# A four-layer graph network on one core: the order of work in its prologue

**Profile.** How to read it: one execution, slowest core, us unless ns; L and a number is a source line. 1 busy time by engine, 2 the same in 40 slices (tenths; PEclk the granted TensorE clock), 3 DMA queues, 4 the chain that set the end, 5 groups by cost and what they waited for, 6 DMA issues and landing times.

```text
span 2817.3 us, 32362 instructions
## 1 busy us (share of the span) xinstructions
PE 2010.1 (71%) x10926; PEld 1295.5 (46%) x10926; DVE 1620.7 (58%) x2929; ACT 540.8 (19%) x1100; POOL 1526.0 (54%) x1487
## 2 busy tenths in 40 slices
PE   3988555556771999863899999988999516546565
PEld 2544233344331878431344444434888305434354
DVE  7791376664336778225677777757021645656654
ACT  1333123332213534220000000011001101011010
POOL 0005787777776433137777777720001777777763
PEclk9999755556885999986999999999999657777787
DMA  3223646665445989236777777743333334444452
GB/s 116 113 102 109 222 131 173 164 162 163 150 133 130 326 285 333 102 131 207 218 227 224 223 224 225 224 103 117 104 101 105 96 104 142 132 148 133 143 128 86
DMA packets 245587, 454.97 MB, mean 161 GB/s; under 512 B 118029, under 2 KB 148245, under 8 KB 238642
## 3 DMA queue, kind: packets, MB, share of 16 engines
q0 software_dynamic: 88016, 283.11, 33.8%
q1 hardware_dynamic: 63646, 111.60, 11.5%
q10 hardware_dynamic: 93764, 58.28, 6.9%
HBM read 358.46 MB, written 94.48 MB: 161 GB/s over the span
## 4 chain that ended last, share of the span: by engine, by line
PE 31%; POOL 9%; DVE 5%; DMA 5%; issue 4%; DVEq 1%; ACT 0%; SPq 0%; POOLq 0%; ACTq 0%
PE ps_o L1370 14%; POOL G L786 9%; PE ps_o L1418 5%; DMA G<-table,idx 4%; PE ps_T L1350 3%; PE ps_T L1353 3%; PE ps_T L1418 2%; DVE acc L1751 2%; DVE H L2171 1%; PE ps_T L1495 1%; PE ps_o L1495 1%; DVE acc L1757 1%; DMA G<-table_hp,idx 1%; DVE acc L1787 1%; PE ps_m L1454 1%
## 5 line engine op out<-in xcount | busy, mean ns | idle before, releaser
L786 POOL DMA_INDIRECT G<-table,idx x832 | 849.7, 1021 | 258.6 <-issue 211.4
L1757 DVE TENSOR_TENSOR acc<-acc,G 128x256 f32 (+1 forms) x832 | 465.5, 560 | 305.0 <-DMA G<-table,idx 170.4
L786 POOL DMA_INDIRECT G<-table_hp,idx x416 | 441.8, 1062 | 167.8 <-issue 80.4
L1370 PE MATMUL ps_o<-x,wreg 128*128 128x512 bf16 x1875 | 410.0, 380 | 4.0 <-DVE x L2030 4.0
L1751 DVE SCALAR_TENSOR_TENSOR acc<-G,wt,acc 128x256 f32 x416 | 201.6, 485 | 216.1 <-DMA G<-table,idx 150.7
L1370 PEld LDWEIGHTS ps_o<-x,wreg 128*128 128x128 bf16 x1875 | 183.8, 98 | 234.1 <-issue 14.3
L1418 PE MATMUL ps_o<-acc,G 128*128 128x256 bf16 x1700 | 265.5, 274 | 0.0
L718 POOL DMA_INDIRECT table<-H,node_of x25 | 24.0, 961 | 316.9 <-ACT H L1117 316.6
L1197 PE MATMUL ps_o<-wreg,tile_T 128*128 128x512 f32 x400 | 179.9, 603 | 0.0
L1246 PE MATMUL ps_o<-wreg 128*128 128x100 bf16 x588 | 117.8, 370 | 87.0 <-DVE wreg L1863 87.0
L1418 PEld LDWEIGHTS ps_o<-acc,G 128*128 128x128 bf16 x1700 | 167.3, 98 | 20.4
(11 more groups left out here) (295 smaller groups left out, 2977.5 us busy)
## 6 DMA issues: line engine op xcount, KB each, us to landing
table<-G ACTq DMA_DIRECT2D x25, 1024.0 KB, 3.9
wreg<-adj_ranked SPq DMA_DIRECT2D x63, 384.0 KB, 4.5
G<-table,idx POOLq DMA_INDIRECT x832, 2.8
adj<-wreg ACTq DMA_DIRECT2D x13, 800.0 KB, 5.4
adj_ranked<-G SPq DMA_DIRECT2D x25, 416.0 KB, 7.6
G<-adj_ranked SPq DMA_DIRECT2D x25, 416.0 KB, 3.1
wreg<-adj_ranked SPq DMA_DIRECT2D x25, 416.0 KB, 4.8
adj<-acc ACTq DMA_DIRECT2D x12, 800.0 KB, 5.9
```

What stands on the lines that cost most here:

```text
L786: po.indirect_dma_start(out=gathered(width, h, u), out_offset=None, in_=table, in_offset=bass.IndirectOffsetOnAxis(ap=idx[:, kind, r:r + 1 ...
L1370: mm = pe.matmul(sum_bank(j, t)[:, :], piece_of(m, n, z - a)[:, b, (t - a) * P:(t - a + 1) * P], set_part(SETS[j][n - 1 - b], k), start=b ...
L1757: return ve.tensor_tensor(view[:, t, :], view[:, t, :], row, ALU.max if kind == "max" else ALU.add)
```

**Timings so far.**

| | before |
|---|---|
| time, median of 3 runs | 2822.4 us (2816.23 to 2823.47) |
| the profiled execution, its span | 2819.32 us, 2817.3 us |
| TensorE, VectorE, ScalarE, GpSimd busy | 71%, 58%, 19%, 54% of the span |
| VectorE, 34 to 100 us (one-hots) | 65.14 us busy of 66 |
| TensorE, 100 to 327 us | 187.5 us busy of 227, granted clock 0.96 to 1.00 |
| VectorE idle ahead of the layer norm, for the load of x | 8.46 us |
| scatters of node records, GpSimd | 25, mean 966 ns |
| first group of gathers | 416 of 832 gathers of 256 columns, mean 1021 ns |

**Reference program.**

```python
h = jnp.maximum(_layernorm(x, axis=-1), 0.0)
hx = jnp.einsum('ni,rio->rno', h, weight)        # 8 relations
agg = jax.ops.segment_sum(hx[edge_type, src], dst, num_segments=num_nodes)
x = x + agg * 0.5 ** 0.5 + h_bias + (h @ loop_weight) * 0.5 ** 0.5
# then, with other weights on the same edges:
#   L1: SAGE mean, pool (segment_max), gcn, mean, and a linear layer
#   L2: relu(segment_sum(edge_weight * (h @ W)[src], dst))
#   L3: relu(normalised segment_sum of h[src] and of edge_attr, @ W, + bias)
```

**Change tried.** Six things, all in or just behind the prologue. ScalarE norms tile t + 1 (`go_in`) and turns it (`turned0`) a tile further ahead of its use. The first one-hot is made ahead of the layer norm. TensorE's second count of a tile, and behind the last one the carry and the columns, go between the chunks of a tile's multiplication. Each node tile's rank is cast to an integer as soon as it is found and its record scattered then; every second time a tile of x's rows is scattered as well, and the first 18 of these 25 stand ahead of the windows. x is read back behind the slots instead of ahead of them. The first layer's bias is no longer added to x in the third round; the sums begin as bias / 0.5 ** 0.5 instead of zero.

```diff
--- before.py
+++ after.py
@@ -352,7 +352,7 @@
         f_bcol = stats[:, 0:4, 0:4]
 
         ld = sems("ld", "edges x zero_x w0 loopw zero order x2 l3")
-        pr = sems("pr", "const hot hist sums carry key turned pos placed nodes norm flat biased norm_in")
+        pr = sems("pr", "const hot hist sums carry key turned pos placed nodes norm flat x_rows norm_in")
         win_in = [sem(f"win_in{i}") for i in range(TI)]
         spb = sems("spb", "run dve window stored")
         ea = sems("ea", "in0 in1 step sum dve load window")
@@ -394,6 +394,7 @@
         TURNS = -(-len(STEPS) // 4) + 1
         assert TURNS <= RI
         CHUNKS = 16
+        X_EARLY = 18
         EACH = E // CHUNKS
         assert E % CHUNKS == 0 and UPPER + 2 * EACH <= T * HID
 
@@ -671,10 +672,20 @@
             po.affine_select(out=upper, in_=upper, compare_op=ALU.is_gt, fill=0.0,
                              base=0, pattern=[[1, T]], channel_multiplier=-1).then_inc(pr["const"], 1)
 
-            po.wait_ge(pr["pos"], 1)
+            def x_rows(t):
+
+                po.wait_ge(L["t0"]["kept"], t + 1)
+                po.indirect_dma_start(out=table_x[:, :], out_offset=bass.IndirectOffsetOnAxis(ap=pos_i[:, t:t + 1], axis=0),
+                                      in_=x[:, t, :], in_offset=None).then_inc(pr["x_rows"], 16)
+
             for t in range(T):
+                po.wait_ge(pr["pos"], t + 1)
                 po.indirect_dma_start(out=node_rec[:, :], out_offset=bass.IndirectOffsetOnAxis(ap=pos_i[:, t:t + 1], axis=0),
                                       in_=node_rec_s[:, t, :], in_offset=None).then_inc(pr["placed"], 16)
+                if t % 2:
+                    x_rows(t // 2)
+            for t in range(T // 2, X_EARLY):
+                x_rows(t)
             po.wait_ge(pr["nodes"], 1)
 
             po.wait_ge(ld["zero"], 16 * 9)
@@ -686,10 +697,8 @@
                                       in_offset=bass.IndirectOffsetOnAxis(ap=win_at[:, t:t + 1], axis=1))\
                     .then_inc(win_in[t // UN], 16)
 
-            for t in range(T):
-                po.wait_ge(L["t0"]["kept"], t + 1)
-                po.indirect_dma_start(out=table_x[:, :], out_offset=bass.IndirectOffsetOnAxis(ap=pos_i[:, t:t + 1], axis=0),
-                                      in_=x[:, t, :], in_offset=None).then_inc(pr["placed"], 16)
+            for t in range(X_EARLY, T):
+                x_rows(t)
             po.wait_ge(pr["flat"], TI)
 
 
@@ -907,33 +916,35 @@
 
             def first_tiles(t):
 
-                go_in(t, 0, 1)
                 turned0(t, 0, 1)
+                if isinstance(t, int) and t == UN - 1:
+                    go_in(UN, 1)
+                else:
+                    go_in(t + 1, 0, 1)
                 rows_out(t, 0, t)
-            loop(act, UN, first_tiles)
-
-            def next_in(t, s):
-                go_in(t, s)
-                turned0(t, s)
+            go_in(0, 0, 1)
+            loop(act, UN, first_tiles, tail=1)
 
             def pair_out(k):
+                last = isinstance(k, int) and k == (T - UN) // 2 - 1
                 for u in range(2):
                     t = k * 2 + u + UN
-                    if not (isinstance(k, int) and k == (T - UN) // 2 - 1 and u):
-                        next_in(t + 1, u)
+                    if not (last and u):
+                        turned0(t + 1, u)
+                    if not last:
+                        go_in(t + 2, 1 - u)
                     rows_out(t, 1 - u, k + UN * u)
-            next_in(UN, 1)
+            turned0(UN, 1)
+            go_in(UN + 1, 0)
             loop(act, (T - UN) // 2, pair_out, tail=1)
-
-
-            act.wait_ge(pr["placed"], 32 * T)
-            act.dma_start(x[:, :, :], table_x[:, :].rearrange("(t p) f -> p t f", p=P)).then_inc(ld["x2"], 16)
 
 
             act.wait_ge(ld["order"], 96)
             for q in range(4):
                 act.dma_start(slots_p[32 * q:32 * q + 32, :], slots_dram[:, :].rearrange("(n q) f -> q n f", q=4)[q])\
                     .then_inc(ld["order"], 16)
+            act.wait_ge(pr["x_rows"], 16 * T)
+            act.dma_start(x[:, :, :], table_x[:, :].rearrange("(t p) f -> p t f", p=P)).then_inc(ld["x2"], 16)
 
 
             done = 0
@@ -956,7 +967,7 @@
                     act.dma_start(adj[hb][:, at:at + P].rearrange("(h l) c -> l h c", l=P), adj_tile[b])\
                         .then_inc(ab[f"stored{b}"], 16)
 
-            act.wait_ge(pr["biased"], 1)
+            act.wait_ge(acc_done, GB)
             act.wait_ge(ld["zero"], 16 * 9)
             act.dma_start(f_wfc, wfc_in.rearrange("(k p) n -> p k n", p=P)).then_inc(fo["right"], 16)
             for a, v in enumerate((b1_in, b2_in, b3_in, b4_in)):
@@ -1189,7 +1200,9 @@
                 w(pe, S["lhs"], t + 1 - ago)
                 turn(S, t, s, [P] * KD)
 
-            def multiply0(t, s):
+            def multiply0(t, s, beside={}):
+                if isinstance(t, int) and t == 0:
+                    pe.wait_ge(ld["loopw"], 1)
                 pe.wait_ge(S["lhs"], t + 1)
                 for c in range(4):
                     w(pe, S["out"], (t - 1) * 4 + c + 1)
@@ -1197,29 +1210,33 @@
                         mm = pe.matmul(ps_o[c][:, :], tile_T[:, s, k * P:(k + 1) * P], w0[:, k, c * HID:(c + 1) * HID],
                                        start=k == 0, stop=k == KD - 1)
                     mm.then_inc(S["mm"], 1)
+                    if c in beside:
+                        beside[c]()
                 w(pe, S["kept"], t)
                 for k in range(KD):
                     pe.matmul(ps_o[4][:, 0:D], tile_T[:, s, k * P:(k + 1) * P], loopw[:, k, :], start=k == 0, stop=False)
                 pe.matmul(ps_o[4][:, 0:D], ident[:, :], x[:, t, :], start=False, stop=True).then_inc(S["mm"], 1)
 
 
+            def carry():
+                pe.wait_ge(pr["sums"], 1)
+                pe.matmul(ps_m[0:T, 0:2], upper, tot, start=True, stop=True).then_inc(pr["carry"], 1)
+
+            def columns():
+                pe.wait_ge(pr["key"], 1)
+                for a, row in enumerate((0, 3, 4)):
+                    mm = pe.transpose(ps_m[:, P + a * 32:P + a * 32 + T], hist[:, row, :], ident[0:T, 0:T])
+                mm.then_inc(pr["turned"], 1)
+
             def first_tiles(t):
-                count(t * 2, 0, isinstance(t, int))
                 turn0(t, 0, 1)
-                count(t * 2 + 1, 1, False)
-                if isinstance(t, int):
-                    pe.wait_ge(ld["loopw"], 1)
-                multiply0(t, 0)
-            loop(pe, UN, first_tiles)
+                count(t * 2, 0, isinstance(t, int) and t == 0)
+                beside = {1: lambda: count(t * 2 + 1, 1, False)}
+                if isinstance(t, int) and t == UN - 1:
+                    beside.update({2: carry, 3: columns})
+                multiply0(t, 0, beside)
+            loop(pe, UN, first_tiles, tail=1)
             turn0(UN, 1)
-
-            pe.wait_ge(pr["sums"], 1)
-            pe.matmul(ps_m[0:T, 0:2], upper, tot, start=True, stop=True).then_inc(pr["carry"], 1)
-
-            pe.wait_ge(pr["key"], 1)
-            for a, row in enumerate((0, 3, 4)):
-                mm = pe.transpose(ps_m[:, P + a * 32:P + a * 32 + T], hist[:, row, :], ident[0:T, 0:T])
-            mm.then_inc(pr["turned"], 1)
 
             def pair(k):
                 for u in range(2):
@@ -1571,11 +1588,6 @@
                                         op0=ALU.mult, op1=ALU.mult).then_inc(ln_ready, 1)
 
 
-            ve.wait_ge(ld["x"], 32)
-            layer_norm()
-            ve.wait_ge(ld["w0"], 16 * (R + 2))
-            ve.tensor_scalar(loopw, loopw, HALF, None, ALU.mult).then_inc(ld["loopw"], 1)
-
             def hot(step, s):
                 at = bass.ds(step * HC, HC)
                 ve.tensor_tensor(lo_hot[:, s, :, :], bc(edge_b[:, 0, at], P),
@@ -1589,7 +1601,13 @@
                 for s in range(2):
                     w(ve, pr["hist"], i * 2 + s - 1)
                     hot(i * 2 + s, s)
-            loop(ve, HS // 2, hot_dst)
+            hot(0, 0)
+            ve.wait_ge(ld["x"], 32)
+            layer_norm()
+            ve.wait_ge(ld["w0"], 16 * (R + 2))
+            ve.tensor_scalar(loopw, loopw, HALF, None, ALU.mult).then_inc(ld["loopw"], 1)
+            hot(1, 1)
+            loop(ve, HS // 2, hot_dst, first=1)
 
             ve.wait_ge(pr["hist"], HS)
             ch.link(ve.tensor_copy(hist[:, 0, :], ps_m[0:T, 0:P]))
@@ -1610,15 +1628,15 @@
             for a in range(3):
                 ch(ve.tensor_copy(cols[:, a, :], ps_m[:, P + a * 32:P + a * 32 + T]))
             ch.sync()
+            ch(ve.tensor_copy(node_rec_s[:, :, 1], cols[:, 0, :]))
+            ch(ve.tensor_copy(node_rec_s[:, :, 2], cols[:, 1, :]))
+            ch(ve.tensor_scalar(node_rec_s[:, :, 0], iota_f[:, 0:T], float(P), part_f[:, :], ALU.mult, ALU.add))
+            ch.sync()
             ve.wait_ge(ld["order"], 32)
             for t in range(T):
```

(20 more changed lines are left out.)

**Estimate beforehand.** The prediction took the first gathers, at 326.82 us, to wait for two chains, rows and indices, so both must move. 43 us there plus 5 in the gathers made 48: 2775 us, range 2763 to 2793.

**After the run.** The kernel now needs 1.9% less time.

| | before | changed |
|---|---|---|
| time, median | 2822.93 us (2816.23 to 2824.58, 4 runs) | 2769.2 us (2768.16 to 2770.66, 4 runs) |
| ratio to before | | 0.9813, 95% interval 0.9800 to 0.9826 |
| span of the profiled execution | 2817.3 us | 2768.8 us |
| first gather issued | 326.82 us | 280.47 us |
| last of the 416 gathers of that stage issued | 893.42 us | 844.42 us |

The kernel became faster by 1.87%, 53.7 us by these medians. In the two traces 46.35 us of it lie ahead of the first gather and 2.65 more between the first and the last gather; from there to the end nothing is added (48.5 us at the end of the span, 49.0 at the last gather). The profiled execution of the kernel before (2819.32 us) was 3.6 us under its median and that of the changed kernel (2770.66 us) 1.5 over, so the traces show less than the medians.

The account below looks back on a forecast made before the run.

Parts of the forecast that it names:

- The row chain: Writing table0's rows before the first gather: pitch near 8.7 us instead of 10.32, about 35 us, plus 7; gathers near 284.
- its first term: TensorE's 1.70 us wait for ScalarE's tile_in goes from each tile's pitch: about 35 us over 20 tiles.
- The index chain: Sorting and indices before the first gather: keys about 12 us earlier, some 30 us of scatters beside ranks; sums about 283.
- Which of them ends last: At the first gathers' start the two chains balance, rows near 284 and sums about 283: about 43 us earlier.
- The bias: In the gathers, the 6.82 us bias add leaves VectorE, the later engine there: counted as 5 us.
- The sum: Whole kernel: 43 us from the earlier gathers plus 5 us in the gathers, 48 us.
- The feared way to a slower kernel: TensorE, without gaps, gets half its clock for eight of 20 tiles: 69 us more, 2843 us; slower given 0.03.

**Why the prediction was right.**

The main cause of the gain: two chains had to end before the first gather, one that writes the rows of the table and one that sorts the nodes and lays out the indices, and the change shortened both. The last write of a row came 46.6 us earlier, and the sums were full 39.0 us earlier (281.5 instead of 320.5). The first gather moved from 326.82 to 280.47 us, 46.35 of the 52 to 54 us that the medians show. With the look-ahead of the row chain alone undone the kernel took 2808.89 us, 39.7 more than the changed one; with the scatters alone put back behind the ranks, 2800.75, 31.6 more; and the kernel before with the new row order alone gained 3.6 us, with an interval that includes none. The two losses sum to 71 us, more than the whole gain: neither part brings its time without the other. The edits that only start the two chains earlier (the first one-hot, the counts, the carry and the columns) had no run of their own; what they are worth is read from the traces.

Point by point:

- *The row chain.* The forecast was that TensorE's wait for the normed tile goes, a pitch near 8.7 us per tile instead of 10.32, about 35 us over 20 tiles, and 7 us from an earlier start. Measured: a pitch of 8.38, and a sixth tile whose relation product starts 7.3 us earlier, at 107.75 in the changed kernel (second fence) instead of 115.05:

```profile
115.05 7.03 PE L1197 MATMUL ps_o<-wreg,tile_T 128*128 128x512 f32 x16
```

```profile
107.75 7.03 PE L1210 MATMUL ps_o<-wreg,tile_T 128*128 128x512 f32 x16
```

The last write of a row went from 321.92 to 275.29, 46.6 us earlier, which leaves 39.3 for the 20 tiles. Of these, 31.9 are the 18 pauses for tile_in that the trace of the kernel before shows (1.36 to 1.99 us each); 3.4 are two of its tiles that ran at a lower clock, 8.74 us for multiplications that take 7.03 in the others; and the rest, 0.22 per tile, is that the next transpose is 0.06 us shorter and starts 0.16 us before the end that the trace gives the last multiplication. The step was right and its first term 4 us short: the forecast took the pause and the work of one tile, 1.70 and 8.62 us from its first start to its last end, for all of them, and did not see the two tiles at the lower clock.
- *The index chain.* Keys about 12 us earlier (11.6: the copy of the keys at 102.59 instead of 114.21), 30 us of scatters beside the ranks (31.1: the wait for the records fell from 44.70 to 13.63), casts for 3 us (1.5: the pitch of a rank went from 3.59 to 3.65, 25 times), and windows held to about 218 by the x row of tile 17 (issued at 217.49, the first window at 218.76). Sums ready near 283: they were full at 281.5.
- *Which of them ends last.* The forecast had them level, at 284 and 283. In the changed kernel the row chain ended last: the first gather stands at 280.47, 5.18 us behind the last write of a row, and the sums need not all be full by then, since a gather waits for its own piece only. The forecast timed the index chain by the sums alone. With the scatters put back, where this chain did end last, it was GpSimd's own queue that held the gathers: the last x row was issued at 309.34, the first gather at 310.60, and the sums had been full since 308.2.
- *The bias.* The forecast was 5 us for taking the 6.82 us add out of VectorE's third round. The traces of the kernel before and of the changed one show 2.65 between first and last gather, the means of three traces with the add and three without it 5.1, and with the add alone put back the kernel took 2773.5 us, 4.3 more. The delay is there by the 64th gather, which leaves 93.7 to 95.0 us after the first with the add and 88.5 to 89.0 without: VectorE, and not GpSimd alone, sets the pace of these rounds.
- *The sum.* The forecast was 43 + 5 = 48 us. The pair of traces shows 46.35 + 2.65 = 49.0, the medians 52.0 to 53.7; with 5.1 for the bias the sum would be 51.5.
- *The feared way to a slower kernel* was half the clock for TensorE in eight tiles of its denser work, 69 us. The opposite is in the rows. The windows of the trace of the kernel before and of the changed one over the 20 tiles, with the busy times of PE, PEld, DVE, ACT and POOL, then PE's granted clock, the share of DMA and GB/s:

```profile
115.00:322.00 207.00, 174.89 (x478) 86.42 (x476) 122.71 (x231) 73.32 (x137) 71.38 (x74) 0.98 0.37 131
```

```profile
107.00:276.00 169.00, 167.62 (x478) 86.79 (x478) 118.74 (x242) 71.17 (x138) 71.65 (x75) 1.00 0.46 162
```

With pauses of 1.4 to 2 us in each tile the granted clock averaged 0.98, without them 1.00, the upper of its two levels (2.4 GHz; the lower is 1.2). The Trainium skill, "TensorE: Matmul & The Clock Gate", section "Part 1: The HAM clock gate", says that "the default state is throttled, and activity releases the throttle"; these traces agree in so far as only those with pauses have tiles at a lower clock, but 31 of the 36 pauses of the two traces that have them (the kernel before, and the changed one with the look-ahead undone) were followed by none.

**What to carry to other kernels.**

Where a stage starts on the later of two chains, write both ends down before pricing a change, and count an engine's own queue (here GpSimd's x rows) as part of the chain: one chain 38.7 us shorter moved the start of the gathers by 1.3 us and the time by 3.6, not clear of none, while with the other chain moved too, undoing it cost 39.7. Give an in-order engine the work of both chains in the order in which it falls due (GpSimd's record scatters beside the ranks, x rows into the gaps between them), and norm a tile one step further ahead so that TensorE does not wait for it. The Trainium skill, "Perfetto Trace Analysis", section "Optimization Strategies", advises, where the matmul engine is idle, to optimize the engines that block the critical path. Which path that is decides here: in the kernel before with the new row order alone TensorE's waits went and the time hardly moved, because the other chain had become the critical one.

**What the runs showed of the hardware that was not expected.**

TensorE's granted clock was a little higher in the dense stage. In the kernel before, two of the 20 tiles took 8.74 us for the 16 multiplications that take 7.03 to 7.09 in the others, and the clock over 177 to 186 us and over 283 to 292 us was 0.81:

```profile
176.72 0.44 PE L1173 MATMUL ps_T<-ident,tile_in 128*128 128x128 f32 x2 [1.97 <-ACT tile_in L888]
176.99 8.74 PE L1197 MATMUL ps_o<-wreg,tile_T 128*128 128x512 f32 x16
...
282.74 0.44 PE L1173 MATMUL ps_T<-ident,tile_in 128*128 128x128 f32 x2 [1.97 <-ACT tile_in L888]
283.01 8.74 PE L1197 MATMUL ps_o<-wreg,tile_T 128*128 128x512 f32 x16
```

Three tiles of the run with the look-ahead undone show the same (8.61 us at 147.5, 8.74 at 190.8, 8.78 at 275.9; clock 0.83 over 147 to 157). All five follow pauses of 1.97 to 1.99 us. These two traces have 14 pauses of 1.96 to 1.99 us and 22 of 1.36 to 1.70, and none of the shorter ones was followed by a slower tile; nor does any of the 20 tiles of the changed kernel show it. Why five of the 14 and not the others stays open.

The filling of the sums from the bias row came in eight copies on VectorE. In the changed kernel seven of them, of three tiles each (128x768), took 0.95 us at the median, and the eighth, of four tiles (128x1024), took 0.69: more elements in less time. The two other traces with this filling show the same (0.94 and 0.68). Why was not tried.
